# The last row block of an adjacency product with residual and layernorm, finished in two pieces

**Profile.** One profiled execution on the slowest core, in us unless ns is written; L12 is line 12 of the kernel. 1 busy time (PEld: TensorE's weight loads), 2 busy tenths in 40 slices (PEclk: granted clock), 3 DMA queues, 4 the chain that ended last, 5 costly groups with the idle time before them and its releaser, 6 DMA issues.

```text
span 934.8 us, 12924 instructions
## 1 busy us (share of the span) xinstructions
PE 918.0 (98%) x4066; PEld 752.6 (81%) x4066; DVE 835.7 (89%) x1332; ACT 724.9 (78%) x1255; POOL 306.4 (33%) x263
## 2 busy tenths in 40 slices
PE   7899999999999999999999999999999999999996
PEld 5688888888888888888888888888788788788785
DVE  3989999998989898989898989999999999999995
ACT  6978787777778787777777777776877877887883
POOL 4745665554636435346344353221000000000000
PEclk9999999999999999999999999999999999999999
DMA  7267777778787877877777777776999999999990
GB/s 304 69 242 255 260 267 260 251 269 315 279 311 285 302 293 294 302 289 305 287 299 293 298 285 288 299 299 280 417 417 420 412 403 395 411 380 423 401 394 29
DMA packets 46931, 287.12 MB, mean 307 GB/s; under 512 B 5360, under 2 KB 5392, under 8 KB 14096
## 3 DMA queue, kind: packets, MB, share of 16 engines
q1 hardware_dynamic: 44560, 282.11, 78.3%
q10 hardware_dynamic: 2304, 4.20, 1.2%
HBM read 282.09 MB, written 4.19 MB: 306 GB/s over the span
## 4 chain that ended last, share of the span: by engine, by line
PE 97%; DVE 1%; ACT 1%; DMA 1%; issue 0%; SPq 0%; ACTq 0%
PE bank L602 25%; PE bank L604 25%; PE bank L607 25%; PE bank L569 6%; PE bank L570 6%; PE bank L571 6%; PE bank L617 1%; PE bank L545 1%; PE bank L628 1%; DMA scaled<-W 1%; DVE part L439 0%; ACT scaled L332 0%; ACT o_sb L375 0%; SPq L229 0%; DVE lo_ring L420 0%
## 5 line engine op out<-in xcount | busy, mean ns | idle before, releaser
L420 DVE TENSOR_TENSOR lo_ring<-a_ring,hi_ring 128x1024 fp32r<-128x1024 f32 x512 | 619.4, 1239 | 71.6 <-ACT hi_ring L359 68.9
L359 ACT CAST hi_ring<-a_ring 128x1024 fp32r<-128x1024 f32 x512 | 536.0, 1055 | 168.7 <-PE bank L607 155.6
L602 PE MATMUL bank<-hi_ring,mix_lo 128*128 128x512 f32 x1024 | 408.6, 399 | 0.0
L604 PE MATMUL bank<-hi_ring,mix_hi 128*128 128x512 f32 x1024 | 399.3, 390 | 0.0
L607 PE MATMUL bank<-lo_ring,mix_hi 128*128 128x512 f32 x1024 | 315.5, 389 | 0.0
L602 PEld LDWEIGHTS bank<-hi_ring,mix_lo 128*128 128x128 f32 x1024 | 192.6, 188 | 42.7 <-issue 3.4
L604 PEld LDWEIGHTS bank<-hi_ring,mix_hi 128*128 128x128 f32 x1024 | 192.6, 188 | 42.6 <-issue 3.8
L607 PEld LDWEIGHTS bank<-lo_ring,mix_hi 128*128 128x128 f32 x1024 | 192.3, 188 | 41.0
L272 POOL TENSOR_TENSOR scaled<-scaled 128x512 f32<-128x512 f32 x64 | 82.8, 1293 | 319.9 <-DVE lo_ring L420 310.6
L332 ACT ACTIVATE scaled<-bank,node 128x128 f32<-128x128 f32 x512 | 145.4, 367 | 5.0 <-PE bank L571 3.6
L282 POOL TENSOR_TENSOR mix_lo<-mix_raw,mix_hi 128x128 fp32r<-128x128 f32 x64 | 132.4, 2069 | 11.8 <-DVE lo_ring L420 7.6
(11 more groups left out here) (33 smaller groups left out, 239.7 us busy)
## 6 DMA issues: line engine op xcount, KB each, us to landing
a_ring<-adj SPq DMA_DIRECT2D x256, 1024.0 KB, 5.2
xT<-x_cols SPq DMA_DIRECT2D x16, 256.0 KB, 4.9
x_last<-x_cols SPq DMA_DIRECT2D x16, 256.0 KB, 8.1
x_blk<-x_rows SPq DMA_DIRECT2D x16, 256.0 KB, 5.3
out<-o_sb ACTq DMA_DIRECT2D x16, 256.0 KB, 7.4
scaled<-W SPq DMA_DIRECT2D x4, 256.0 KB, 4.3
w_sb<-W SPq DMA_DIRECT2D x1, 8.0 KB, 2.4
w1T_sb<-W1T SPq DMA_DIRECT2D x1, 8.0 KB, 4.7
```

What stands on the lines that cost most here:

```text
L359: nc.scalar.copy(hi_ring[:, x % RING], a_ring[:, i % AR, 2 * (x % 2):2 * (x % 2) + 2]).then_inc(hi_done, 1)
L420: nc.vector.tensor_tensor(lo_ring[:, x % RING], a_ring[:, i % AR, 2 * (x % 2):2 * (x % 2) + 2], hi_ring[:, x % RING], ALU.subtract).then_i ...
L602: nc.tensor.matmul(sums, mix_lo[:, slot(t + n)], hi_ring[:, s, n], start=(x == first[u] and n == 0), stop=False)
L604: nc.tensor.matmul(sums, mix_hi[:, slot(t + n)], hi_ring[:, s, n], start=False, stop=False)
```

**Old kernel.**

| | before |
|---|---|
| median of 3 runs | 937.03 us (936.26 to 938.0) |
| profiled execution, its own time | 936.83 us |
| its span in the profile | 934.8 us |
| PE, DVE, ACT busy | 98%, 89%, 78% |
| chain that ended last, by engine | PE 97%, DVE 1%, ACT 1%, DMA 1% |
| granted TensorE clock, mean | 0.994 |
| normalising piece of 128x128 on ACT (L375) | 64 instructions, mean 483 ns |
| bn_stats of block 15, 128x128 on DVE (L491) | 4 instructions, mean 281 ns |

**Computes.**

```python
def reference(x, adj, W1, W2, b):              # x (8192, 128), adj (8192, 8192), all float32
    node = x @ W1                              # (8192, 16)
    hw = einsum('nc,kcf->nkf', x, W2)          # W2 (16, 128, 128)
    mix = einsum('nk,nkf->nf', node, hw)       # (8192, 128)
    y = relu(adj @ mix + node @ b)             # b (16, 128)
    return layernorm(x + y)                    # over the 128 columns, eps 1e-5
```

**Change tried.** It acts on block 15 alone (END in the code). The drain to fin is two instructions of 128x256. The four transposes go two by two into two banks, each pair after its half of the drain. The residual is two instructions of 128x256. The moments, the root, the scale and the shift stay as they are. Of the four normalising pieces ScalarE does two, and VectorE does two as a tensor_scalar. Each engine's half, 128 KB in rows of 1 KB, has its own store: one through ScalarE's queue and one through SyncE's.

```diff
--- before.py
+++ after.py
@@ -49,6 +49,7 @@
     UNITS = len(CHUNKS) * NB
     LAST = UNITS - NB
     STEPS = 2 * TILES + 4
+    END = NB - 1
     assert F == P and KB == 4 and KA == 8 and KV == 8 and TILES * P == NB * ROWS
 
     base = [sum(CHUNKS[:c]) for c in range(len(CHUNKS))]
@@ -177,6 +178,7 @@
         rstd_done = sem("rstd_done")
         shift_done = sem("shift_done")
         normed = sem("normed")
+        normed_dve = sem("normed_dve")
         out_stored = [sem(f"out_stored{s}") for s in range(2)]
 
         def bank_no(tile, q):
@@ -247,8 +249,11 @@
                     rows += 1
                 load_adj(i)
             assert halves == HALVES and lasts == NB and rows == NB
+            sp.wait_ge(normed_dve, QT // 2)
+            sp.dma_start(out[NB - 1, :, ROWS // 2:], o_sb[:, END % 2, QT // 2:].rearrange("p q f -> p (q f)")
+                         ).then_inc(out_stored[END % 2], 16)
             for s in range(2):
-                sp.wait_ge(out_stored[s], 16 * NB // 2)
+                sp.wait_ge(out_stored[s], 16 * (NB // 2 + (s == END % 2)))
 
         @block.gpsimd
         def _(pool):
@@ -371,13 +376,18 @@
                 act.wait_ge(shift_done, e + 1)
                 if e >= 2:
                     act.wait_ge(out_stored[e % 2], 16 * (e // 2))
-                for q in range(QT):
+                for q in range(QT // 2 if e == END else QT):
                     nc.scalar.activation(o_sb[:, e % 2, q], y_sb[:, e % 2, q], ACT.Identity,
                                          scale=rstd[:, e % 2, q:q + 1], bias=shift[:, e % 2, q:q + 1]
                                          ).then_inc(normed, 1)
 
             def store(e):
 
+                if e == END:
+                    act.wait_ge(normed, QT * e + QT // 2)
+                    act.dma_start(out[e, :, 0:ROWS // 2], o_sb[:, e % 2, 0:QT // 2].rearrange("p q f -> p (q f)")
+                                  ).then_inc(out_stored[e % 2], 16)
+                    return
                 act.wait_ge(normed, QT * (e + 1))
                 act.dma_start(out[e], o_sb[:, e % 2].rearrange("p q f -> p (q f)")).then_inc(out_stored[e % 2], 16)
 
@@ -469,7 +479,10 @@
                 if blk >= 2:
 
                     dve.wait_ge(o_turned, blk - 1)
-                nc.vector.tensor_tensor(fin[:, blk % 2], acc[u % ACCS][:], acc_sb[:, blk], ALU.add).then_inc(drained, 1)
+                halves = [slice(0, ROWS // 2), slice(ROWS // 2, ROWS)] if blk == END else [slice(0, ROWS)]
+                for n in halves:
+                    nc.vector.tensor_tensor(fin[:, blk % 2, n], acc[u % ACCS][:, n], acc_sb[:, blk, n], ALU.add
+                                            ).then_inc(drained, 1)
 
             def residual(e):
 
@@ -478,13 +491,21 @@
                 if e >= 2:
 
                     dve.wait_ge(normed, QT * (e - 1))
-                nc.vector.scalar_tensor_tensor(out=y_sb[:, e % 2].rearrange("p q f -> p (q f)"), in0=turned[e % 2][:],
-                                               scalar=0.0, in1=x_blk[:, e % XR], op0=ALU.max, op1=ALU.add
-                                               ).then_inc(y_done, 1)
+                y = y_sb[:, e % 2].rearrange("p q f -> p (q f)")
+                if e < END:
+                    nc.vector.scalar_tensor_tensor(out=y, in0=turned[e % 2][:], scalar=0.0, in1=x_blk[:, e % XR],
+                                                   op0=ALU.max, op1=ALU.add).then_inc(y_done, 1)
+                    return
+                for half in range(2):
+                    n = slice(ROWS // 2 * half, ROWS // 2 * (half + 1))
+                    dve.wait_ge(o_turned, e + 1 + half)
+                    nc.vector.scalar_tensor_tensor(out=y[:, n], in0=turned[(e + half) % 2][:, n], scalar=0.0,
+                                                   in1=x_blk[:, e % XR, n], op0=ALU.max, op1=ALU.add
+                                                   ).then_inc(y_done, 1)
 
             def moments(e):
 
-                dve.wait_ge(y_done, e + 1)
+                dve.wait_ge(y_done, e + 1 + (e == END))
                 if e >= 2:
                     dve.wait_ge(mv_done, QT * (e - 1))
                 for q in range(QT):
@@ -509,6 +530,14 @@
                 dve.wait_ge(rstd_done, e + 1)
                 nc.vector.scalar_tensor_tensor(out=shift[:, e % 2], in0=mv[:, e % 2, :, 0], scalar=-1.0,
                                                in1=rstd[:, e % 2], op0=ALU.mult, op1=ALU.mult).then_inc(shift_done, 1)
+
+            def normalise(e):
+
+                dve.wait_ge(shift_done, e + 1)
+                dve.wait_ge(out_stored[e % 2], 16 * (e // 2))
+                for q in range(QT // 2, QT):
+                    nc.vector.tensor_scalar(o_sb[:, e % 2, q], y_sb[:, e % 2, q], rstd[:, e % 2, q:q + 1],
+                                            shift[:, e % 2, q:q + 1], ALU.mult, ALU.add).then_inc(normed_dve, 1)
 
             for q in range(4):
 
@@ -532,6 +561,7 @@
                     variances(ends[x - 9])
                 if x - 11 in ends:
                     scales(ends[x - 11])
+            normalise(END)
 
         @block.tensor
         def _(pe):
@@ -624,6 +654,16 @@
                     pe.wait_ge(y_done, e - 1)
                 else:
                     pe.wait_ge(scaled_done, KA * TILES)
+                if e == END:
+                    pe.wait_ge(y_done, e)
+                    for q in range(QT):
+                        if q == QT // 2:
+                            pe.wait_ge(drained, LAST + e + 2)
+                        n = slice(P * q, P * (q + 1))
+                        ins = nc.tensor.transpose(turned[(e + 2 * q // QT) % 2][:, n], fin[:, e % 2, n], ident[:])
+                        if 2 * q % QT == QT - 2:
+                            ins.then_inc(o_turned, 1)
+                    return
                 for q in range(QT):
                     ins = nc.tensor.transpose(turned[e % 2][:, P * q:P * (q + 1)], fin[:, e % 2, P * q:P * (q + 1)],
                                               ident[:])
```

**After the run.** About level: a run takes 0.13% less time than it did.

The changed kernel takes 935.05 us (median of 22 runs, 932.76 to 936.57) against 936.24 us before (median of 22 runs, 934.11 to 938.0). The ratio is 0.9987 with a 95% interval of 0.9981 to 0.9993: 1.2 us faster, which is less than 0.2%, and the interval does not reach 1.

A forecast was written before the change was run, and what follows sets the result against it. TensorE was taken to bound the kernel up to about 926.4 us, with a serial tail after it. Savings of 0.45 (front) and 0.78 us (normalisation), stores nothing, made 1.2 us of 937.03: 935.8 us, range 934.7 to 937.0.

The forecast's parts named there:

- the gain lies in the tail alone, one to one: Block 15's tail, where nothing overlaps: savings come off the end, at most part of 8.4 us; nothing gained before 926.4 us.
- The normalisation: Block 15's tail: ScalarE's four pieces take 1.65 us, two 0.87 us; VectorE's two about 0.5 us; 0.78 us saved.
- The front: Start of block 15's tail: drain, transposes and residual in halves over two banks, 2.13 us to about 1.65; some 0.45 us saved.
- The stores: End of block 15's tail: two halves, same bytes in smaller packets, SyncE's some 0.4 us earlier; counted for nothing either way.
- The route to a slower kernel: End of the tail: SyncE's store lands after 5.2 us instead of 2.0, time about 938.5 us; chance of slower 0.06.
- the base: Whole kernel before the change: 937.03 us, the time the forecast gain of 1.2 us was set against.

**Why the prediction was right, and which terms were mis-sized.**

The main cause of the 1.2 us is that the serial tail behind the last matmul, from the last block's drain to the end of the span, went from 8.40 to 7.09 us. In it each engine waits for the one before, so what a step gives up comes off the end. This is shown by taking parts of the change away: drain, transposes and residual changed alone gave a tail of 8.06 us, normalisation and stores changed alone 7.41 us, and the two savings (0.34 and 0.99 us) add up to the 1.31 us of the whole change within 0.02 us. The times agree: the medians differ by 936.24 - 935.05 = 1.19 us and the means of the same runs by 936.30 - 934.93 = 1.37 us.

**That the gain lies in the tail alone, one to one.** Right, as far as the times can tell. The rival is that it lies in the stream of matmuls before. With the mean span of all runs less the tail of the one traced, the part before the last drain is 934.01 - 8.40 = 925.6 us for the kernel before (35 runs), 925.9 us for the whole change (22 runs), and 925.4 to 925.8 us for the four kernels that keep a part of the change and were timed (11 or 12 runs each), with no order by what they change. A mean of these is good to 0.2 to 0.3 us, so a gain of 1.2 us there is out and one of a few tenths is not. Single spans of one kernel vary by 0.7 to 1.1 us (standard deviation), which is why two of them, 934.8 and 934.6 us, could not show the change.

**The normalisation, forecast 0.78 us.** Right within 0.01 us: four pieces on ScalarE took 1.65 us, two take 0.88 us, and after the first piece the store is issued 0.78 us earlier. VectorE's two were forecast at about 0.5 us, from the bn_stats of the same shape (mean 281 ns each). They took 0.60 us, as a tensor_scalar took 342 ns; they are ready first, so that costs nothing. With all four given back to ScalarE and the two stores kept, the tail was 7.75 us, 0.66 us more than with the change.

**The front (drain, transposes, residual), forecast 0.45 us.** The mechanism was right, the size was not: 0.32 us. By the forecast's own steps, 2.13 us less 1.65 us, it would even have been 0.48 us. The step that missed put the first half of the residual at 0.85 us behind the start of the drain; it began at 1.05 us. The first drain piece took 0.43 us as forecast. The hand-over to TensorE and the first pair of transposes took 0.05 + 0.45 = 0.50 us, where the forecast left 0.43 us. Then VectorE needed 0.12 us to start, for which it had counted nothing; the kernel before needed 0.03 us at this place, without the extra wait that the halves put into VectorE's queue. These lines of the chain of waits of the changed kernel show it (start us, us, what; "DVEq" is a wait that VectorE's queue handles itself, and "issue" is time in which the engine waited for nothing that the profile shows):

```profile
927.50 0.43 DVE fin L484
927.93 0.04 issue
927.98 0.45 PE bank L663 x2
928.43 0.03 issue
928.46 0.05 DVEq L501
928.51 0.04 issue
928.55 0.27 DVE y_sb L502
928.82 0.08 issue
928.89 0.42 DVE y_sb L502
```

The second half then starts 0.34 us behind the first, and ends at 1.81 us instead of the forecast 1.65. With one bank in place of two, and so with the residual behind all four transposes, the stretch from the drain to the moments was 2.18 us, against 1.84 with the change and 2.16 before: halves in themselves gain nothing, and the gain is the residual's first half running beside the second pair of transposes. The Trainium skill, PSUM — Partial Sum Buffer, section "PSUM bank collisions raise a hardware error", says that two engines may not touch one bank in the same 32-partition quadrant at the same time, even at different columns; so in one bank the overlap would not be allowed. No run here shows such a collision; what the runs show is that the second bank, with the early start that it was used for, buys 0.33 us of tail.

The price of a halved VectorE instruction was sized well. Drain and residual of 128x512 took 692 and 691 ns, and their halves of 128x256 took 411 to 424 ns each. So two halves hold more time than a whole, and only their overlap (0.75 us for both) keeps that to 0.06 us. The Trainium skill, VectorE: DVE Perf Modes, section "The TRN2 errata — SBUF-src ops pay a fixed extra latency per instruction", gives (N+151)/0.96 ns for a float32 tensor_tensor of N columns. As an estimate from it that is 691 ns for the whole and 424 ns for a half; the trace agrees, to 1 ns for the drain as a whole and its first half, and the second half lies 13 ns below.

**The stores, counted as nothing.** This is the other step that missed: they gave 0.21 us. The forecast had seen that SyncE's store would start earlier (0.4 us, measured 0.27 us) and gave that no worth. The end of the span followed ScalarE's issue by 2.49 to 2.50 us with one store of 256 KB, in three kernels, and by 2.27 to 2.29 us with two of 128 KB, in three others. Both ways the bytes need 0.8 to 0.9 us on the 16 DMA engines; with two stores the first bytes flow 0.28 us sooner against ScalarE's issue, and both halves together need 0.07 us more. With one store put back alone, the tail was 7.30 us, 0.21 us more. So the sum of 1.2 us came out near the 1.31 us of the tail partly by luck: the 0.13 us too many at the front were covered by the 0.21 us that the stores were not given.

**The route to a slower kernel, a store on SyncE that takes 5.2 us.** Not taken: it landed after 1.7 us, against 1.8 for ScalarE's. The 5.2 us were those of 1 MB loads that ran beside each other. The page of the kernel before has a closer row, the same stores of 256 KB over the whole run (count, KB each, median us to landing):

```profile
out<-o_sb ACTq DMA_DIRECT2D x16, 256.0 KB, 7.4
```

Their median is 7.4 us, while the last two, with no load beside them, took 2.0 us. In eleven of the twelve last slices of that page the DMA engines are busy for 90% or more. So the same store took 5.4 us longer in the stream of loads than behind it, and a row taken in a stream of loads tells little of a store in the quiet tail.

**The time itself.** 935.8 us was forecast and 935.05 measured. The difference was forecast well, with the two misses inside it; the base was not, since the 937.03 us of three runs lay 0.8 us above the median of 22.

**What to carry to other kernels.**

When a change acts only on the serial tail, read it from the tail: the stretches that seven traces of kernels with different parts of this change have in common agree within about 0.02 us (the moments, root, scale and shift took 2.06 us in all seven), while the times of one kernel spread here over up to 4.4 us. Read the end of the span finer than the 0.1 us of the page: rounded, the gain of the split store looked like 0.17 us, and it was 0.21 us. Splitting an operation paid here only where its halves gave another engine something to do at the same time, which was done with a second PSUM bank; splitting alone gave nothing. The largest single gain was the simplest: giving half of the last elementwise step to an idle engine (0.66 us of the 1.31 us, with the stores split in both kernels that were compared).

**What the runs showed of the hardware.**

- A hand-over from TensorE to VectorE took 0.12 us when VectorE had a further wait in its queue (927.98 + 0.45 to 928.55 in the changed kernel) and 0.03 us in the kernel before, where it had none; one from VectorE to TensorE took 0.05 us.
- A store of 256 KB took 7.4 us to land (median of 16) in the kernel before, most of them beside loads that kept the DMA engines busy for 90% or more, and 2.0 us once the loads had ended.
- On quiet DMA engines a store of 256 KB landed 2.0 us after its issue and one of 128 KB after 1.7 to 1.8 us, of which the bytes' own flow was 0.84 us for 256 KB; most of the time of such a store is not its bytes. The Trainium skill, DMA: Bandwidth & Descriptors, section "Anatomy of one DMA — SWDGE (gpsimd) path", fits GpSimd's DMAs with a fixed 2.0 us plus bytes / 436e9 s. As an estimate by that, half the bytes would save 0.30 us, and 256 KB would take 2.6 us; the stores measured here, from ScalarE's and SyncE's queues, save 0.2 to 0.3 us by half the bytes and take 2.0 us, so the slope agrees and the fixed part is lower.
- ScalarE's normalising piece of 128x128 took 0.39 us from one to the next and VectorE's two took 0.60 us together, so an even split left VectorE's half ready 0.28 us ahead. A split in which VectorE takes more was not tried.
